# Key units moved up among the cross stage's first scores, the norm moved back, and the second batch's zeros of values moved from one stage's beginning into the end of the one before

## The chip, the cores and the metric

The kernel runs on the 8 cores of one Trainium2 chip. Each core computes 2 of the 16 batches, and the cores exchange nothing. The metric is the device time of one execution in microseconds, that of the slowest core. A core has five engines with a queue of their own each: TensorE (PE: matrix products; PEld is its weight load), VectorE (DVE), ScalarE (ACT), GpSimd (POOL) and SyncE (SP, which issues most of the DMAs). They wait for each other through semaphores.

## What is computed

Two decoder layers on x (16 batches, 256 rows, 128 columns), with a second input ctx (16, 1601, 128). Every step is added to x and normalised; this is the part of the reference that orders them:

```
x = _layernorm(x + _L0_attn_ref(x, ...))                    # "rope": 16 heads of 8, rotary positions
x = _layernorm(x + _L0_xattn_ref(x, ctx_1024, ...))         # "wide": 16 heads of 64 over 1601 rows of ctx
x = _layernorm(x + _L0_ffn_ref(x, ...))
x = _layernorm(x + _L1_attn_ref(x, ...))                    # "chunked": 16 heads of 8 over 256 rows
x = _layernorm(x + _L1_xattn_ref(x, ctx_1024, ctx_1024, ...))  # "cross": 16 heads of 8 over 1601 rows of ctx
x = _layernorm(x + _L1_ffn_ref(x, ...))                     # eight experts, the best one for each row
```

The change lies where "chunked" ends and "cross" begins. Each of these is softmax(q k / sqrt(8)) v for each head, and the norm takes the mean and the variance over the 128 columns.

## The kernel before

Each stage is a block of the program with one instruction list for each engine; a block ends when all engines have come to its end. The four attentions come one after the other, then the experts. `attention8` writes the three attentions with heads of 8, so the chunked and the cross stage are two calls of it. It treats 4 heads at a time (a group), 4 groups to a batch, 2 batches.

All engines walk through the same list of units, and each does its own part of a unit or nothing. Units are tuples such as ("K", g, i), a key unit. What bounds the order is thus one list, and a unit moved in it moves on every engine that has a part in it. TensorE, ScalarE, VectorE and GpSimd keep in order only through semaphores. Products of units go to the shared banks 5 to 7 of PSUM by `BankPlan`, in turn; a unit begins when the one before it in its bank is freed.

The softmax subtracts row maxima, which are found ahead of the exponentials. For the cross stage and one group these are 32 chunks (4 heads, 2 halves of the queries, 4 quarters of the keys). For each chunk TensorE makes a product of 400 or 401 columns (L815) in one of three banks, and VectorE reduces it to a maximum (L839). A chunk waits until the maximum of the chunk three places before it has been taken. After the 32nd the maxima are reduced and negated (L847 to L853), turned by TensorE (L828) and added to the queries' rows (L862).

The work of the cross stage that doesn't need its input x is made beside the chunked stage: "beside" units. Two groups of key units (g = 0, 1) and all value units of its first batch are made there in the body. A key unit ("K", g, i) is: three products of up to 512 columns by TensorE (L479; the unit with i = 3 has 65 columns), two passes by ScalarE into `cross_raw` and `cross_hi` (L496, L497), and a subtraction by GpSimd into `keys` (L504). ScalarE's passes wait until the subtraction two key units earlier is done, as `cross_raw` and `cross_hi` have two places.

The end of the chunked stage is `order`, written out by hand. Ahead of it, at the end of the body's last group, stand the turning of x ("X": TensorE L624, ScalarE L657) and the first query unit. "X" waits for the norm of batch 0 (`x_ready`). In `order`: "FG", "EO", "EW" are the last head group's division by its sums, the turning of the result and the output product with the layer norm's sums (VectorE L1239 to L147); "EN" is the norm itself. For it GpSimd makes the root (`root`, L1187, on two numbers a row), and VectorE two TENSOR_SCALARs of 128 x 128 in SBUF (L1249). ("first", ch) are the 32 chunks, `q` the query units (TensorE L645, VectorE L726 and L730, then four DMAs by SyncE, L603), `late` the eight key units of groups 2 and 3.

In the body of batch 1, the last group begins on GpSimd with the root of batch 0's norm (`if g == 3 and b: root(b)`); no key unit follows it there. In `order` GpSimd has parts in the key units and in "EN" (the root of batch 1).

`set_values(k, pool, 1)` zeroes the second batch's half of the tile `values` (GpSimd MEMSET, 128 x 6656 numbers, L183) and then sets a column of ones in each head (L188). The first reader that waits for it is the cross stage's first value unit of batch 1, made in the third group of its batch 0 (L523, semaphore `values_set`). In the kernel before, it stands first in GpSimd's list of the cross stage.

Of the kernel before, what the change touches and what calls it, by code (L numbers as in the profile page):

```python
# [93 lines left out]
def spread(others, chunks, before=False):  # L94

    out, n, m = [], len(others), len(chunks)
    for i in range(max(n, 1)):
        some = chunks[i * m // max(n, 1):(i + 1) * m // max(n, 1)]
        out += some + others[i:i + 1] if before else others[i:i + 1] + some
    return out  # L100
# [81 lines left out]
def clear_values(k, b, first, end):  # L182
    k.nc.gpsimd.memset(values_of(k)[:, b, first:end], 0.0)  # L183


def set_ones(k, pool, b):
    pool.drain()
    k.nc.gpsimd.memset(values_of(k)[:, b, :, :, DH:DH + 1], 1.0).then_inc(k.values_set, 1)  # L188


def set_values(k, pool, b):
    clear_values(k, b, 0, CKT)
    set_ones(k, pool, b)
# [688 lines left out]
def attention8(k, kind, w, made, rows, beside=None, also=None, prologue_made=False, first_made=False, following=None):  # L882
# [9 lines left out]
    cross, rope, chunked = kind == "cross", kind == "rope", kind == "chunked"  # L892
# [69 lines left out]
    with ExitStack() as c:  # L962
# [29 lines left out]
        def over_batches(body):  # L992
            for b in range(NB):
                body(b, b % 2)

        with nc.Block() as block:
            @block.sync
            def _(sp):
                if rope:
                    sp.dma_start(x[:, 0], k.x_src[0].rearrange("(t p) d -> p t d", p=128)).then_inc(k.x_ld[0], 16)  # L1000
                    sp.dma_start(k.ident[:], k.ident_src).then_inc(k.const_ld, 16)
                    sp.dma_start(k.ident16[:], k.ident16_src).then_inc(k.const_ld, 16)
                if not prologue_made:
                    made.load(sp)
                if beside and beside.before_sync:
                    beside.before_sync(sp)
                for t, src in loads:
                    sp.dma_start(t[:], src).then_inc(w_ld, 16)
                if rope:
                    sp.dma_start(x[:, 1], k.x_src[1].rearrange("(t p) d -> p t d", p=128)).then_inc(k.x_ld[1], 16)  # L1010
                for b in range(int(prologue_made), NB):
                    if rope and b == 0:
                        sp.wait_ge(k.apart_set, 1)
                    if chunked and b == 1:
                        sp.wait_ge(k.apart_set, 2)
                    for g in range(made.groups):
                        made.spread(sp, b, g)
                        if also and b:
                            also.sync(sp, g)
                    if beside and beside.after_sync and b == 0:  # L1020
                        beside.after_sync(sp)
                if beside and beside.last:
                    made.wait_made(sp)
                    beside.made.load(sp)
                    sp.wait_ge(t_full, NG * STEPS)
                    for g in range(beside.made.groups):
                        beside.made.spread(sp, 0, g)
                if also:
                    for n in range(NG, 2 * NG):
                        also.sync(sp, n)  # L1030
# [152 lines left out]
            @block.gpsimd  # L1183
            def _(pool):
                def root(n):
                    pool.wait_ge(ve_ready, n)
                    nc.gpsimd.tensor_tensor(rstd[:], ve[:], minus_half[:, 0:QT], ALU.pow).then_inc(rstd_ready, 1)  # L1187

                def unit(b, u):
                    if u[0] == "beside" and beside.pool:  # L1190
                        beside.pool(pool, *u[1])
                    elif u[0] in "QK":
                        made.pool(pool, b, u)

                if rope:
                    nc.gpsimd.memset(QZ[:], 0.0).then_inc(k.apart_set, 1)
                    nc.gpsimd.memset(k.minus_half[:], -0.5)
                    pool.drain()
                if beside and beside.before_pool:
                    beside.before_pool(pool)  # L1200
                if cross:
                    set_values(k, pool, 1)
                for u in prologue:
                    unit(-1, u)

                def body(b, par):
                    for g in range(NG):
                        if g == 3 and b:
                            root(b)
                        if beside and beside.pool or b < NB - 1:  # L1210
                            for u in units(b, g):
                                unit(b, u)
                        if also:
                            also.pool(pool, b, g)
                over_batches(body)
                for u in post:
                    if u[0] == "beside":
                        unit(NB, u)
                    elif u[0] == "EN":
                        root(NB)  # L1220
# [938 lines left out]
def decoder(nc, ins, out):  # L2159
    with ExitStack() as c:  # L2160
        k = core_buffers(nc, c)
        k.x_src, k.ident_src, k.ident16_src = ins["x"], ins["ident"], ins["ident16"]

        def of(part):
            return {n[len(part) + 1:]: v for n, v in ins.items() if n.startswith(part + "_")}

        wide, cross = of("wide"), of("cross")
        chunked = attention8_operands(k, c, "chunked", of("chunked"))
        chunked_rows = attention8_rows(k, c, "chunked", chunked)
        with ExitStack() as cw:  # L2170
            context = wide_context(k, cw, wide, ins["ctx"])
            operands = wide_operands(k, cw, wide, context, chunked)

            def load_context(act):
                context.load_weights(act)
                context.load(act, 0)

            turned = [("C", i) for i in range(4)]
            made = mixed([("K", p, i, 0) for p in range(4) for i in range(4)], [("V", half, t, 0) for half in range(2) for t in range(CKT)])
            made = [(-1, u) for u in [("W",)] + turned + made]  # L2180
            made[NEXT_CONTEXT_AT:NEXT_CONTEXT_AT] = [(0, u) for u in turned + [("Z",)]]
            with ExitStack() as cr:
                operands8 = attention8_operands(k, cr, "rope", of("rope"))
                attention8(k, "rope", of("rope"), operands8, attention8_rows(k, cr, "rope", operands8), beside=Beside(
                    "wide", made, operands, early=20, last=[(-1, ("X",))] + [(-1, ("Q", p)) for p in range(3)],
                    before_act=load_context, before_pool=operands.set_queries, after_sync=context.load_next))
            wide_attention(k, wide, operands, chunked, chunked_rows)

        context = cross_context(k, c, cross)
        made = [(-1, u) for u in [("W",)] + [("K", g, i) for g in range(2) for i in range(4)] + [("V", i) for i in range(4)]]  # L2190
        late = [("beside", (-1, ("K", g, i))) for g in range(2, NG) for i in range(4)]
        operands = attention8_operands(k, c, "cross", cross, context)
        cross_rows = attention8_rows(k, c, "cross", operands)
        x_turned, q = ("beside", (-1, ("X",))), [("beside", (-1, ("Q", g))) for g in range(NG)]
        chunks = [("first", ch) for ch in range(cross_rows.CA)]
        order = [("FG", 0), q[1], ("EO",), q[2], ("EW",)] + chunks[:6] + [("EN",)]
        order += spread(late[:3], chunks[6:14]) + [q[3]] + spread(late[3:], chunks[14:])
        following = Following(cross_rows, order + [("turn", "cross", ("MT", 3))], early=[x_turned, q[0]])
        attention8(k, "chunked", of("chunked"), chunked, chunked_rows, prologue_made=True, first_made=True, following=following, beside=Beside(
            "cross", made, operands, last=[(-1, ("X",))] + [(-1, ("Q", g)) for g in range(NG)],  # L2200
            before_sync=context.load_weights))
        weights = expert_weights(k, c, of("moe"))
        attention8(k, "cross", cross, operands, cross_rows, prologue_made=True, first_made=True, also=weights)
        experts(k, out, weights)
# [138 lines left out]
```

## Time and profile before

| what | value |
|---|---|
| time, median of 3 runs | 862.93 us (862.35 to 863.67) |
| the profiled execution | 864.03 us |
| its span, slowest core (6) | 862.2 us |
| the other cores' spans | 852.7 to 859.6 us |
| TensorE (PE) busy | 736.4 us, 85% of the span |
| VectorE (DVE) busy | 640.6 us, 74% |
| ScalarE (ACT) busy | 483.3 us, 56% |
| GpSimd (POOL) busy | 412.7 us, 48% |

The span runs from a core's first instruction to its last; the execution's time has 1.8 us around that. Busy shares are means over the whole span, over stages with different limits. The chunked stage's end and the cross stage's first scores take some 30 us of it (579 to 611 us), and only there does the change act.

### The profile page before, as it was taken

What the parts mean: (1) busy time and instruction counts of PE and PEld (TensorE: products, weight loads), DVE (VectorE), ACT (ScalarE), POOL (GpSimd) and SP (SyncE); (2) the same over time, 40 slices, a digit from 0 to 9 for tenths busy, and PEclk for the clock granted to TensorE, in tenths of its full rate; (3) what the DMA queues carried; (4) which work ended last, traced back from release to release, by engine and by line L of the source; (5) the groups of instructions that cost most, each with busy time, mean ns of one, the idle gap of its engine ahead of it and who ended that gap; (6) DMA issues with size and microseconds to landing.
All of it is one profiled execution on the core that took longest, in us unless ns stands there. A gap on an engine that the chain in (4) does not pass through costs nothing. (4 is left out here: it accounts for less than half of the span.)

```text
span 862.2 us, 16125 instructions; the slowest of 8 cores (852.7 to 862.2 us)
## 1 busy us (share of the span) xinstructions
PE 736.4 (85%) x5684; PEld 361.9 (42%) x5684; DVE 640.6 (74%) x1359; ACT 483.3 (56%) x910; POOL 412.7 (48%) x358
## 2 busy tenths in 40 slices
PE   1777875888888999999978996886799999999896
PEld 1433431344444555655545664442233333332443
DVE  2667867678888888788887777887887888881445
ACT  1235671345556666566654421663477777676785
POOL 4713350466666666576667682522432226300463
PEclk9979996899999999999999996998899999998899
DMA  6010104000000000000001001100010002000000
GB/s 183 10 41 7 32 1 113 1 20 20 20 20 20 21 20 21 20 20 21 20 2 29 12 15 39 26 2 13 2 33 29 29 29 72 28 2 1 1 1 13
DMA packets 20045, 21.69 MB, mean 25 GB/s; under 512 B 5076, under 2 KB 14038, under 8 KB 19966
## 3 DMA queue, kind: packets, MB, share of 16 engines
q1 hardware_dynamic: 18048, 18.81, 8.2%
q10 hardware_dynamic: 1918, 1.87, 0.8%
q8 instruction: 45, 0.74, 0.4%
q14 instruction: 34, 0.28, 0.1%
HBM read 12.27 MB, written 0.26 MB: 15 GB/s over the span
## 5 line engine op out<-in xcount | busy, mean ns | idle before, releaser
L1661 POOL TENSOR_TENSOR wide_acc<-wide_acc,exps 128x512 f32<-128x512 f32 (+1 forms) x164 | 209.8, 1279 | 88.3 <-ACT exps L1612 75.7
L1142 ACT ACTIVATE exps<-banks 128x512 f32<-128x512 f32 (+1 forms) x272 | 154.1, 597 | 91.0 <-PE banks L1041 89.1
L1612 ACT ACTIVATE exps<-banks 128x512 f32<-128x512 f32 (+1 forms) x208 | 122.2, 597 | 118.0 <-PE banks L1492 107.6
L1700 DVE TENSOR_REDUCE wide_mpart<-banks 128x1 f32<-128x400 f32 (+1 forms) x256 | 138.2, 571 | 47.5 <-PE banks L1470 35.9
L839 DVE TENSOR_REDUCE cross_mpart<-banks 128x1 f32<-128x400 f32 (+1 forms) x256 | 132.6, 568 | 28.3 <-PE banks L815 24.6
L1470 PE MATMUL banks<-keys,wide_Q 128*128 128x400 f16 (+1 forms) x256 | 84.9, 354 | 31.6 <-DVE wide_mpart L1700 23.1
L1504 PE MATMUL banks<-exps,values 128*64 128x256 f32 (+1 forms) x832 | 111.8, 393 | 0.0
L1491 PE MATMUL banks<-wide_Q,keys 128*128 128x256 f16 (+1 forms) x416 | 102.9, 275 | 0.7 <-DVEq L1719 0.7
L1492 PE MATMUL banks<-wide_Q,wide_whole 128*128 128x256 f16 (+1 forms) x416 | 102.6, 275 | 0.0
L329 ACT ACTIVATE keys<-banks 64x512 f16<-64x512 f32 (+1 forms) x128 | 64.0, 500 | 46.6 <-PE banks L301 45.4
L815 PE MATMUL banks<-keys,queries_apart 128*128 128x400 f16 (+1 forms) x256 | 79.7, 348 | 8.2 <-DVE cross_mpart L839 5.9
L1041 PE MATMUL banks<-queries_apart,keys 128*128 128x512 f16 (+1 forms) x208 | 79.8, 392 | 6.0 <-ACT exps L1142 2.3
L353 DVE TENSOR_TENSOR keys<-banks,keys 64x512 f16<-64x512 f32 (+1 forms) x128 | 73.4, 574 | 13.7 <-ACTq L330 9.8
L504 POOL TENSOR_TENSOR keys<-cross_raw,cross_hi 128x512 f16<-128x512 f32 (+1 forms) x32 | 30.2, 946 | 97.2 <-ACT cross_hi L497 97.0
L1054 PE MATMUL banks<-exps,values 128*32 128x256 f32 (+1 forms) x832 | 68.6, 403 | 0.0
L1504 PEld LDWEIGHTS banks<-exps,values 128*64 128x64 f32 (+1 forms) x832 | 51.5, 137 | 36.7 <-issue 18.7
L1470 PEld LDWEIGHTS banks<-keys,wide_Q 128*128 128x128 f16 x256 | 23.5, 98 | 85.7 <-DVE wide_mpart L1700 57.1
L310 PE MATMUL banks<-wide_wv_parts,contextT 128*128 128x512 f16 (+1 forms) x156 | 43.5, 390 | 9.8 <-DVEq L1234 3.3
L1491 PEld LDWEIGHTS banks<-wide_Q,keys 128*128 128x128 f16 (+1 forms) x416 | 41.4, 100 | 19.0 <-ACT exps L1612 3.5
L815 PEld LDWEIGHTS banks<-keys,queries_apart 128*128 128x128 f16 x256 | 22.8, 99 | 60.9 <-DVE cross_mpart L839 46.3
L1492 PEld LDWEIGHTS banks<-wide_Q,wide_whole 128*128 128x128 f16 (+1 forms) x416 | 41.5, 100 | 16.1 <-issue 0.5
L333 ACT ACTIVATE values<-banks 128x512 f32<-128x512 f32 (+1 forms) x52 | 30.9, 595 | 27.7 <-PE banks L310 27.4
(243 smaller groups left out, 1132.3 us busy)
## 6 DMA issues: line engine op xcount, KB each, us to landing
wide_whole<-keys SPq DMA_DIRECT2D x32, 200.1 KB, 3.1
moe_whole<-in_moe_w SPq DMA_DIRECT2D x16, 256.0 KB, 3.1
wide_whole<-in_ctx ACTq DMA_DIRECT2D x1, 768.0 KB
wide_whole<-in_ctx SPq DMA_DIRECT2D x1, 768.0 KB
wide_whole<-in_wide_wk ACTq DMA_DIRECT2D x1, 512.0 KB, 6.2
wide_whole<-in_wide_wv ACTq DMA_DIRECT2D x1, 512.0 KB, 7.6
queries_apart<-room SPq DMA_DIRECT2D x32, 16.0 KB, 1.8
room<-in_wide_wq SPq DMA_DIRECT2D x1, 512.0 KB, 3.3
```

The lines of the kernel that those rows point to most:

```text
L353: nc.vector.tensor_tensor(K1[o, u[1] % 4, i, a:z], M(b, u)[r, 0:z - a], K1[r, u[1] % 4, i, a:z], ALU.subtract)
L815: last = nc.tensor.matmul(out[:, 0:z - a], QZ[:, par, 4 * g + j, t * 128:t * 128 + 128], KO[:, par, g, a:z], start=True, stop=True, skip_g ...
L839: nc.vector.tensor_reduce(mpart[:, t, j, part:part + 1], k.ps[:, score_banks[ch % AB], 0:cuts[part + 1] - cuts[part]], AX.X, ALU.max).then ...
L1041: nc.tensor.matmul(psB[0:kn[kt], i], KO[:, par, g, kt * 128:kt * 128 + kn[kt]], QZ[:, par, 4 * g + 2 * i:4 * g + 2 * i + 2, :], start=True ...
L1142: nc.scalar.activation(P[0:kn[kt], (g * STEPS + s) % 8].rearrange("p j q -> p (j q)"), psB[0:kn[kt], s % 2], ACT.Exp, scale=SCALE).then_in ...
L1470: nc.tensor.matmul(k.ps[:, SCORE_BANKS[ch % AB], 0:z - a], Q1[:, p % 4, i, t * 128:t * 128 + 128], K1[:, p % 4, i, a:z], start=True, stop= ...
L1491: nc.tensor.matmul(out, K1[:, p % 4, i, ks], Q1[:, p % 4, i, :], start=True, stop=False, skip_group_check=True)
L1492: last = nc.tensor.matmul(out, K2[:, p % 2, i, ks], Q2[:, p % 4, i, :], start=False, stop=True, skip_group_check=True)
L1504: last = nc.tensor.matmul(psO[i * DQ:(i + 1) * DQ, 0:S], V[0:kn[t], t, (2 * p + i) * DQ:(2 * p + i + 1) * DQ], P[0:kn[t], (p * KT + t) % 8 ...
L1612: nc.scalar.activation(P[0:kn[t], (p * KT + t) % 8].rearrange("k i q -> k (i q)"), psB[0:kn[t], (p * KT + t) % 2], ACT.Exp, scale=SCALE).t ...
L1661: nc.gpsimd.tensor_tensor(out[0:kn[t]], out[0:kn[t]], exps_of(p, t)[0:kn[t]], ALU.add).then_inc(p_summed, 1)
L1700: nc.vector.tensor_reduce(mpart[:, t, 1 - i, part:part + 1], k.ps[:, SCORE_BANKS[ch % AB], 0:cuts[part + 1] - cuts[part]], AX.X, ALU.max). ...
```

## The change

The zeros and ones of the second batch's values leave the cross stage's beginning and are set by GpSimd in the chunked stage, behind its body and ahead of its part in `order`. In `order` the first three key units of groups 2 and 3 move up: two of them stand behind the third chunk (before: one behind the 6th chunk and the norm, one behind the 8th chunk), the third behind the 6th (before: the 11th). The norm moves from behind the 6th chunk to behind the 10th, and the fourth query unit from behind the 14th to behind the norm. The other five key units are spread over the remaining 22 chunks instead of over the last 18. The sequence of units that take a bank is the same in both.

```diff
@@ attention8, GpSimd
-                if cross:
-                    set_values(k, pool, 1)
                 for u in prologue:
                     unit(-1, u)
...
                 over_batches(body)
+                if chunked:
+                    set_values(k, pool, 1)
                 for u in post:
                     if u[0] == "beside":
                         unit(NB, u)
@@ decoder
-        order = [("FG", 0), q[1], ("EO",), q[2], ("EW",)] + chunks[:6] + [("EN",)]
-        order += spread(late[:3], chunks[6:14]) + [q[3]] + spread(late[3:], chunks[14:])
+        order = [("FG", 0), q[1], ("EO",), q[2], ("EW",)] + chunks[:3] + late[:2] + chunks[3:6] + late[2:3] + chunks[6:10]
+        order += [("EN",), q[3]] + spread(late[3:], chunks[10:])
```

`spread(late, chunks)` places the key units evenly, each ahead of its share of the chunks: before, K, 2 chunks, K, 3, K, 3, then the query unit, then K, 3, K, 4, K, 3, K, 4, K, 4. After: K, 4 chunks, K, 4, K, 5, K, 4, K, 5 behind the query unit.

## Rows read from the trace of the kernel before

**Rows 1.** The page's first line.
```profile
span 862.2 us, 16125 instructions; the slowest of 8 cores (852.7 to 862.2 us)
```
**Rows 2.** The list of cores: span and mean granted clock.
```profile
core 0: 859.6 us, clock 0.960
...
core 6: 862.2 us, clock 0.951
```
**Rows 3.** Timeline, core 6, VectorE: start, length, operation, count [idle time before, releaser].
```profile
589.23 2.97 DVE L839 TENSOR_REDUCE cross_mpart<-banks 128x1 f32<-128x400 f32 x6
592.12 0.59 DVE L1249 TENSOR_SCALAR x<-chunked_y,chunked_mv,chunked_rstd 128x128 f32<-128x128 f32 x2
...
594.93 1.54 DVE L839 TENSOR_REDUCE cross_mpart<-banks 128x1 f32<-128x400 f32 x3 [0.89 <-PE banks L815]
...
598.21 0.54 DVE L726 TENSOR_SCALAR cross_hi<-banks,cross_bq,cross_lo 128x256 f16<-128x256 f32 x1
599.17 0.48 DVE L730 SCALAR_TENSOR_TENSOR cross_QC<-banks,cross_bq,cross_hi 128x256 f16<-128x256 f32 x1 [0.43 <-issue]
599.79 8.75 DVE L839 TENSOR_REDUCE cross_mpart<-banks 128x1 f32<-128x400 f32 x18
```
**Rows 4.** Timeline, core 7, VectorE: its maxima behind the norm.
```profile
589.00 4.02 DVE L839 TENSOR_REDUCE cross_mpart<-banks 128x1 f32<-128x400 f32 x8 [0.27 <-PE banks L815]
```
**Rows 5.** Timeline, core 6, TensorE, from the turning of x.
```profile
579.83 0.44 PE L624 MATMUL banks<-identity,x 128*128 128x128 f32 x2
...
586.49 0.68 PE L815 MATMUL banks<-keys,queries_apart 128*128 128x400 f16 x3 [0.19 <-DMA queries_apart<-cross_QC]
589.85 1.48 PE L815 MATMUL banks<-keys,queries_apart 128*128 128x401 f16 x3 [2.69 <-DVE cross_mpart L839]
591.12 1.49 PE L479 MATMUL banks<-contextT,cross_wk_parts 128*128 128x512 f16 x3
...
603.49 0.81 PE L479 MATMUL banks<-contextT,cross_wk_parts 128*128 128x512 f16 x3
```
**Rows 6.** Windows, core 6: length, busy of PE, PEld, DVE, ACT, POOL, clock, DMA.
```profile
579.80:586.50 6.70, 4.09 (x25) 2.25 (x26) 3.78 (x12) 1.22 (x4) 0.00 (x0) 1.00 0.04 10
589.85:596.10 6.25, 6.25 (x16) 2.30 (x17) 5.09 (x12) 2.71 (x4) 1.47 (x3) 0.50 0.03 7
```
**Rows 7.** Timeline, core 6, GpSimd.
```profile
577.44 0.69 POOL L1187 TENSOR_TENSOR chunked_rstd<-chunked_ve,minus_half 128x2 f32<-128x2 f32 x1 [6.26 <-DVE chunked_ve L147]
589.40 0.69 POOL L1187 TENSOR_TENSOR chunked_rstd<-chunked_ve,minus_half 128x2 f32<-128x2 f32 x1 [11.27 <-DVE chunked_ve L147]
594.08 1.15 POOL L504 TENSOR_TENSOR keys<-cross_raw,cross_hi 128x512 f16<-128x512 f32 x1 [3.99 <-ACT cross_hi L497]
...
611.31 5.65 POOL L183 MEMSET values<- 128x6656 f32 x1 [4.12 <-POOLq L996]
...
626.94 1.16 POOL L504 TENSOR_TENSOR keys<-cross_raw,cross_hi 128x512 f16<-128x512 f32 x1 [9.40 <-ACT cross_hi L497]
```
**Rows 8.** Timeline, core 6, VectorE: norms and a layer norm's last sum.
```profile
385.97 1.60 DVE L1751 TENSOR_SCALAR x<-wide_y,wide_mv,wide_rstd 128x128 f32<-128x128 f32 x2
...
521.59 0.39 DVE L147 TENSOR_SCALAR wide_ve<-wide_mv 128x2 f32<-128x2 f32 x1
...
579.15 0.59 DVE L1249 TENSOR_SCALAR x<-chunked_y,chunked_mv,chunked_rstd 128x128 f32<-128x128 f32 x2
```
**Rows 9.** Timeline, core 6, GpSimd, at the first two of those times.
```profile
385.96 1.26 POOL L1658 TENSOR_TENSOR wide_acc<-exps 128x512 f32<-128x512 f32 x1 [1.14 <-ACT exps L1612]
...
521.51 0.45 POOL L188 MEMSET values<- 128x208 f32 x1
```
**Rows 10.** Lines L1249 and L147 alone: shortest/median/longest in ns, first and last start.
```profile
L1249 DVE TENSOR_SCALAR x<-chunked_y,chunked_mv,chunked_rstd x4: 336/339/340, 579.2 to 592.4; 128x128 f32<-128x128 f32 x4
L147 DVE TENSOR_SCALAR chunked_ve<-chunked_mv x2: 169/169/169, 577.2 to 589.2; 128x2 f32<-128x2 f32 x2
```
**Rows 11.** Timeline, core 6, ScalarE: a key unit's second pass.
```profile
593.23 0.77 ACT L497 ACTIVATE cross_hi<-banks,cross_lob,cross_lo 128x512 f16<-128x512 f32 x1
```

## The prediction, made before the changed kernel ran

> **What bounds the kernel now.** The page comes first, for the span [rows 1], then the list of cores: the slowest, core 6, ends 2.6 us behind the next [rows 2], so what is priced here must hold on every core to move the time, and is priced on core 6. Then the timeline of VectorE around the edit. In the end of the chunked stage VectorE works through 32 row maxima of the cross stage's first scores, from 589.23 to 608.54 (599.79 + 8.75). Packed, one comes every 0.48 us (18 in 8.75, the last lasting 0.57) [rows 3]. This engine sets the end of the stage: the last maximum releases the transposes, and then the block ends. The reader is to see that it loses little there: 0.27 us ahead of the 7th maximum on core 7 [rows 4], 0.89 ahead of the 9th on core 6 [rows 3], and 0.43 inside the fourth query unit.
>
> Why it loses: TensorE stands still for 2.69 us while VectorE does the layer norm's sums, and its granted clock then falls to the lower of its two levels, 1.2 of 2.4 GHz [rows 5, 6]. A key unit of three products takes 1.49 us there instead of 0.81 [rows 5], longer than the two maxima that are in stock.
>
> Last, GpSimd's queue: it rests 11.27 us ahead of the norm's second root at 589.40, 3.99 us ahead of the first late key unit, and has 9.40 us of rest behind the zeros that open the cross stage at 611.31 [rows 7]. That long hole is where the change puts the zeros.
>
> **The zeros, where they leave.** 5.65 us and a short fill of ones go from the cross stage's beginning. GpSimd then rests until 626.94 [rows 7], so nothing waits for them and nothing is gained: 0. The values themselves are wanted only by the value units two query groups later.
>
> **The zeros, where they go.** GpSimd's last work in the chunked body is the root of batch 0, ending at 578.13 (577.44 + 0.69). The zeros stand right behind it, 578.13 to 583.78, and the ones behind those to about 584.35. The next work of GpSimd is not due before 589.3. By GpSimd alone they are hidden.
>
> But the root's reader is batch 0's norm on VectorE, two TENSOR_SCALARs at 579.15 of 0.34 us each [rows 8, 10]. It cannot start before the root and stands behind two other units, so the zeros always start first, by about 1 us. What happens when such an instruction meets a running GpSimd instruction is in the trace twice. The same operation of the wide stage started at 385.97 beside a GpSimd sum of 1.26 us, and the pair took 1.60 instead of 0.59, ending 0.35 behind the sum's end [rows 8, 9]. And a TENSOR_SCALAR on two numbers, 0.17 us otherwise, took 0.39 at 521.59 beside a fill of ones that ran from 521.51 to 521.96: it ended 0.02 behind it [rows 8 to 10]. The second shows that a fill, which only writes, holds VectorE up too. Neither row shows a fill of 5 us.
>
> I take it that the wait lasts until the fill ends. The pair then ends at 583.78 + 0.35 = 584.13 instead of 579.74: **+4.4 us**. From below 0 (a long fill might let VectorE through between its parts); from above +4.9, if the ones get in between the two. A gain is excluded, as nothing waits for the zeros earlier.
>
> The Trainium skill, "SBUF — State Buffer", Who interferes with whom, has it that VectorE's two-port modes and GpSimd exclude each other, and the one that issues first keeps the shared ports for its whole instruction. By that the wait is the fill's remaining 4.6 us (583.78 less 579.15), as I take it; by the shortest row it would be 0.2.
>
> Does the wait reach the end? TensorE turns x at 579.83 [rows 5], on the norm just done at 579.74. Behind it in TensorE's queue stand the last weighing, the query units, the end of the last head group and all first scores; ScalarE and VectorE follow those. No other work is due, so all of it moves by the 4.4 us.
>
> **TensorE's clock in that hole.** TensorE has nothing from 579.8 to about 584.2, 4.4 us; after 2.69 us the clock fell [rows 5, 6]. It then stayed low for 6.25 us after the work came back. From x's turning to the last output product TensorE is busy 4.09 us at full clock [rows 6]; at half, each piece grows by up to 0.84 of itself (1.49 / 0.81). From below 0, from above 4.09 x 0.84 = 3.4 us. About half of these products stand on the chain (the rest lie beside VectorE's work), and the low clock should cover about half of the stretch: 3.4 / 4 = **+0.8 us**.
>
> **The new order of first scores.** The times are those of before; all move together by the 5.2 us above. Two key units now fill the hole of 2.69 us behind the first three chunks [rows 5]. That would keep the clock up and take away VectorE's 0.27 and 0.89. But the norm is moved past three key units not on VectorE alone: GpSimd runs the same list, so its root is queued behind the three key subtractions. Step by step:
> - The third key unit stands behind the 6th chunk, and that waits for the third maximum, 589.23 + 0.48 x 2 + 0.57 = 590.76. It starts at 590.97 and ends at 591.8 (0.82).
> - ScalarE's two passes take 1.4 us behind a key unit's end (592.61 to 594.00) [rows 5, 11]: 593.2. GpSimd's subtraction is 1.15 [rows 7]: 594.4. The root, 0.69 [rows 7], ends at 595.2.
> - VectorE's ten maxima end at 594.13 (589.23 + 9 x 0.48 + 0.57). It then waits for the root, 1.1 us. In the kernel before, the root was done at 590.09 and the norm at 592.12 waited for nothing [rows 3, 7].
> - Norm and gap 0.7, fourth query unit 1.6 (598.21 to 599.79, its 0.43 in it) [rows 3]: 597.5. The other 22 maxima take 21 x 0.48 + 0.57 = 10.7: 608.2, against 608.54. So −0.3 us, if the clock stays.
> - It should not stay. Chunks 11 to 13 are out by 594.5, and the 14th has no bank before the 11th maximum ends at 598.1: TensorE rests 3.6 us, longer than the 2.69 that brought the clock down. The next key unit then stands between chunks at half clock: the 14th chunk issues at 598.2, the unit from 598.5 to 599.8, the 15th chunk is in its bank at 600.3, and VectorE has been free since 599.5. That is 0.9 us with the next wait, and as much again at the key unit after it, if the clock is still low. I take one and a half: +1.3.
> - GpSimd's next key piece (0.3) lies ready behind the root and meets the norm: +0.2.
>
> Sum on core 6: −0.3 + 1.3 + 0.2 = **+1.2 us**; from below −1.6 (all waits gone: 0.27, 0.89, 0.43), from above +2.8 (clock down from the first chunk on, +0.8 at the third key unit, two full waits later). A core that lost only 0.27 before [rows 4] would lose about 2. The fourth query unit's copies go out two us earlier and nothing waits for them: 0.
>
> **Sum.** 4.4 + 0.8 + 1.2 = +6.4 us. The profiled execution took 864.03 (its span is 862.2, with 1.8 around it), so it would become 870.4. The median of the runs, 862.93, lies 1.1 below it: **869.3 us**, +0.74%. What a measurement of this kernel can tell from no change is about 0.2%, 1.7 us.
>
> **The rivals.**
> - The fill doesn't hold VectorE (or lets it through in pieces). For it: neither row shows a long fill. Against it: the fill of ones did. Then the first two terms go and +1.2 stays: 864.1 us, no measurable change. The same page of the Trainium skill says that an instruction of VectorE with one SBUF input, outside the two-port modes, does not contend; the 1.60 us at 385.97 speaks against counting this one there.
> - The other side, faster: no hold, and the two key units in the hole keep TensorE's clock up through all 32 maxima. The place is the 2.69 us hole, the price the 0.27, 0.89 and 0.43: −1.6, so 861.3 us. It decides itself where the root ends: it would have to be done by 594.1, 1.1 us before the queue order allows. That order speaks against it.
> - The clock stays low: down in the hole of 4.4 us and again behind the norm, on the slowest core. 4.9 + 1.9 + 2.8 = +9.6: 872.5 us. For it: the low clock lasted 6.25 us; against it: on core 7 it cost one wait of 0.27.
>
> **How the numbers follow.** Forecast 0.68 (867.5 to 871.2), low clock 0.14, no hold 0.13, the other side 0.05. The range is 864.0 to 872.0: it leaves out the fast case, half of the cases without a hold that lie below 864.1, and about half of the low clock case. Slower by over 0.2%: 0.68 + 0.14 and a little of the case without a hold (864.7 and up), 0.85. Same: 0.11. Faster: 0.04, as the fast case reaches 0.2% only if it gains all.
>
> **What would show it.** In the profile after: the zeros at about 578 on GpSimd, and beside them the first norm TENSOR_SCALAR on VectorE with a mean far above 0.34 us, ending with the zeros; TensorE's turning of x some 4.4 us later behind the rows ahead of it, with that much idle time; the granted clock half somewhere from 582 to 590; the second root behind three key subtractions instead of ahead of them, and VectorE waiting for it some 1.1 us behind the tenth maximum; the maxima behind the fourth query unit no longer packed. If the norm keeps its 0.34 us beside the zeros, the forecast is wrong, and the time lies near 864. If the norm doesn't wait for the root, the third term is wrong.

## The result, and the profile after

The changed kernel takes 867.80 us (median of 4 runs, 866.88 to 870.34) against 862.69 (862.35 to 863.67): a ratio of 1.0062, with a 95% interval of 1.0047 to 1.0077. That is some 5.1 us slower (867.80 less 862.69). Its profiled execution took 868.61 us. These are its page's first lines, and two rows of its list of cores:

```profile
span 866.8 us, 16125 instructions; the slowest of 8 cores (860.2 to 866.8 us)
...
PE 739.6 (85%) x5684; PEld 363.4 (42%) x5684; DVE 644.9 (74%) x1359; ACT 483.8 (56%) x910; POOL 412.3 (48%) x358
```
```profile
core 6: 860.7 us, clock 0.956
core 7: 866.8 us, clock 0.947
```

The number of instructions is the same as before [rows 1]. VectorE's busy time grew from 640.6 to 644.9 us with no instruction more, so something on it became longer. The slowest core is now core 7, not core 6 [rows 2]; the readings below are of core 7.

To see where the time went, I cut the edit's neighbourhood in two. S1 runs from the layer norm's last sum of batch 0 (L147) to that of batch 1; S2 runs on to the reduction of the row maxima (L847). First GpSimd, in the timeline of core 7 (start, length, operation, idle time ahead and what ended it):

```profile
575.22 0.69 POOL L1187 TENSOR_TENSOR chunked_rstd<-chunked_ve,minus_half 128x2 f32<-128x2 f32 x1 [6.24 <-DVE chunked_ve L147]
575.86 5.64 POOL L183 MEMSET values<- 128x6656 f32 x1
...
594.23 2.40 POOL L504 TENSOR_TENSOR keys<-cross_raw,cross_hi 128x512 f16<-128x512 f32 x2 [12.15 <-ACT cross_hi L497]
...
598.16 0.70 POOL L1187 TENSOR_TENSOR chunked_rstd<-chunked_ve,minus_half 128x2 f32<-128x2 f32 x1
```

The zeros stand right behind batch 0's root, and the second root now stands behind three key subtractions, while before it had the queue to itself [rows 7]. VectorE beside it:

```profile
574.97 0.17 DVE L147 TENSOR_SCALAR chunked_ve<-chunked_mv 128x2 f32<-128x2 f32 x1
576.93 4.71 DVE L1249 TENSOR_SCALAR x<-chunked_y,chunked_mv,chunked_rstd 128x128 f32<-128x128 f32 x2
...
592.92 0.17 DVE L147 TENSOR_SCALAR chunked_ve<-chunked_mv 128x2 f32<-128x2 f32 x1
593.00 4.90 DVE L839 TENSOR_REDUCE cross_mpart<-banks 128x1 f32<-128x400 f32 x10
598.89 0.60 DVE L1249 TENSOR_SCALAR x<-chunked_y,chunked_mv,chunked_rstd 128x128 f32<-128x128 f32 x2 [1.00 <-POOL chunked_rstd L1187]
...
603.65 2.02 DVE L839 TENSOR_REDUCE cross_mpart<-banks 128x1 f32<-128x400 f32 x4 [0.78 <-PE banks L815]
606.45 6.83 DVE L839 TENSOR_REDUCE cross_mpart<-banks 128x1 f32<-128x400 f32 x14 [0.78 <-PE banks L815]
```

The reader is to see three things. The pair of norm instructions that took 0.59 us [rows 8] takes 4.71 and ends at 581.64, 0.14 behind the end of the zeros (575.86 + 5.64 = 581.50); the view counts all of it as busy, and these 4.12 us (4.71 − 0.59) are nearly all of VectorE's extra 4.3. The second norm waits 1.00 us for its root. And behind it the maxima wait twice for 0.78 us; core 6 before waited 0.89 once [rows 3], with two shorter waits around it (0.27 and 0.29 in the same view). TensorE's row of the timeline and its windows (length, busy time of PE, PEld, DVE, ACT and POOL, granted clock, DMA):

```profile
581.73 0.69 PE L624 MATMUL banks<-identity,x 128*128 128x128 f32 x2 [4.15 <-DVEq L1251]
...
601.49 0.51 PE L815 MATMUL banks<-keys,queries_apart 128*128 128x400 f16 x1 [3.20 <-DVE cross_mpart L839]
601.79 1.49 PE L479 MATMUL banks<-contextT,cross_wk_parts 128*128 128x512 f16 x3
```
```profile
581.70:593.00 11.30, 9.62 (x32) 4.81 (x33) 5.94 (x21) 1.36 (x4) 0.38 (x1) 0.50 0.06 15
594.00:600.00 6.00, 3.77 (x18) 1.51 (x17) 4.88 (x12) 3.39 (x7) 4.39 (x5) 1.00 0.00 1
601.50:607.00 5.50, 5.50 (x14) 1.76 (x14) 3.94 (x9) 2.24 (x4) 1.15 (x1) 0.50 0.05 13
```

TensorE stands still for 4.15 us behind the held norm, and then works for the whole of S1's rest at the lower clock, 0.50 from 581.70 to 593.00. Before, the same stretch ran at 1.00 [rows 6]. It stands still again for 3.20 us behind the 13th chunk, the clock falls again, and a key unit takes 1.49 us.

From slowest core to slowest core the span grew by 4.6 us (862.2 to 866.8), and four pieces make it up: S1 took 17.95 us instead of 11.96 (+5.99), S2 20.46 instead of 19.49 (+0.97), core 7 came to the stage 2.22 us earlier (574.97) than core 6 had before (577.19; 577.2 in [rows 10]), and the rest behind the maxima was 0.14 shorter. The +5.99 of S1 are again two: 4.12 in the pair (4.71 − 0.59), and 1.87 between the pair's end and the second L147 (9.41 us before, 11.28 after).

### The profile page after: what moved, and what is told of

It reads as the page before. It is cut to its first block and busy times, and to the rows that moved or that the text cites. A ratio compares the mean times of both kernels' runs of the same rounds, so it can differ in the third digit from the quotient of the medians.

```text
span 866.8 us, 16125 instructions; the slowest of 8 cores (860.2 to 866.8 us)
## 1 busy us (share of the span) xinstructions
PE 739.6 (85%) x5684; PEld 363.4 (42%) x5684; DVE 644.9 (74%) x1359; ACT 483.8 (56%) x910; POOL 412.3 (48%) x358
## 3 DMA queue, kind: packets, MB, share of 16 engines
q1 hardware_dynamic: 18048, 18.81, 8.0%
q10 hardware_dynamic: 1918, 1.87, 0.8%
```

## The experiments

The theory: the zeros hold the norm for the rest of their length (S1), the hole that this opens takes TensorE's clock down, which lengthens the rest of S1, and the new order delays the maxima through the root (S2). The rivals: the fill's own time or place in GpSimd's queue counts, not the norm's form; the 1.87 us are something else than the clock; the order, not the zeros, makes the kernel slow.

Times and stages together, in us. S1 and S2 are means over the 8 cores of the profiled execution, the last two columns are means over the runs that the ratio rests on. e1 to e4 ran on one chip and e5 to e8 on another, each beside runs of the kernel before. The first row is the profiled execution of the kernel before, and the row "after" is from the runs of the section above, so its spans stand beside neither of the two rows "before".

| kernel | S1 | S2 | ratio to before, 95% | mean core's span | slowest core's span |
|---|---|---|---|---|---|
| before, profiled | 11.97 | 18.78 | | | |
| before, beside e1 to e4 | | | | 856.36 | 859.63 |
| before, beside e5 to e8 | | | | 856.62 | 860.45 |
| after | 17.95 | 19.91 | 1.0062 [1.0047, 1.0077] | 863.88 | 866.40 |
| e1, zeros alone | 17.95 | 18.98 | 1.0058 [1.0037, 1.0080] | 862.20 | 864.94 |
| e2, order alone | 11.96 | 20.12 | 1.0009 [0.9995, 1.0022] | 857.71 | 860.30 |
| e3, zeros behind the norm | 11.96 | 18.56 | 1.0004 [0.9992, 1.0016] | 856.68 | 860.43 |
| e4, order with the root first | 11.96 | 18.54 | 0.9981 [0.9968, 0.9994] | 856.00 | 858.00 |
| e5, zeros in 13 pieces | 12.4 or 18.4 | 18.89 | 1.0050 [1.0028, 1.0072] | 859.90 | 864.07 |
| e6, norm in another form | 12.33 | 18.85 | 1.0008 [0.9996, 1.0021] | 858.16 | 860.95 |
| e7, products in the hole | 16.58 | 18.57 | 1.0108 [1.0087, 1.0129] | 866.06 | 869.12 |
| e8, key units apart | 11.96 | 18.81 | 0.9983 [0.9970, 0.9995] | 856.68 | 858.77 |

S2 is from one execution of each kernel, and it varies: with the order of before it is 18.56 to 18.98 (before, e1, e3, e5, e6, e7), as the wait of 0.89 us [rows 3] or one like it comes on some cores and not on others. Differences of up to some 0.4 us in S2 are not read.

**The zeros alone** (e1): the order of before, and the zeros moved.

```diff
-                if cross:
-                    set_values(k, pool, 1)
...
                 over_batches(body)
+                if chunked:
+                    set_values(k, pool, 1)
```

> The order of the kernel before, and only the zeros and ones of the second batch's values moved into the chunked stage's end. Theory (the fill holds VectorE's norm, and TensorE's clock falls in the hole): the pair of norm instructions takes about 4.7 us instead of 0.59, the stretch from batch 0's last layer norm sum to batch 1's grows by about 6.0 us (4.1 of hold and 1.9 of low clock) and the first scores stay near their 18.1 to 19.5 us; the time is 862.7 + 5 to 6 = 868.2 us (867.2 to 869.2). Rival (the new order is what costs, the zeros are hidden): no change, 862 to 863.7 us.

S1 came out at 17.95 us on all cores, exactly that of the whole change, and S2 is within 0.2 of before; the ratio is 1.0058. Two rows of the timeline of its slowest core, 3, GpSimd's and VectorE's:

```profile
577.78 5.64 POOL L183 MEMSET values<- 128x6656 f32 x1
...
578.87 4.71 DVE L1249 TENSOR_SCALAR x<-chunked_y,chunked_mv,chunked_rstd 128x128 f32<-128x128 f32 x2
```

The pair again ends at the end of the fill (583.58 beside 583.42). The zeros are nearly all of the loss.

**The order alone** (e2): only the two lines of `order`.

> The zeros stay at the cross stage's beginning, and only the order of first scores is the new one. Theory (GpSimd's root is queued behind three key subtractions): VectorE waits 1.0 us for it behind the tenth maximum, TensorE rests over 3 us there and its clock falls, one or two waits of 0.8 us follow; the first scores, from batch 1's last sum to the reduction of the maxima, take 19.6 to 20.5 us against 18.1 to 19.5, and the time is 862.7 + 1.2 = 863.9 us (863 to 865). Rival (the key units in the hole pay, the order is a gain and the zeros alone ate it): 861.3 us.

S1 is that of before (11.96), S2 is 20.12 instead of 18.78. VectorE on core 7:

```profile
593.12 0.60 DVE L1249 TENSOR_SCALAR x<-chunked_y,chunked_mv,chunked_rstd 128x128 f32<-128x128 f32 x2 [0.99 <-POOL chunked_rstd L1187]
...
597.88 2.02 DVE L839 TENSOR_REDUCE cross_mpart<-banks 128x1 f32<-128x400 f32 x4 [0.78 <-PE banks L815]
```

The wait for the root and the waits behind it are there without the zeros. The order costs 1.34 us in S2 (1.1 to 1.6 against the range above), and the mean core's span is 1.35 longer (857.71 against 856.36). The slowest core's is 0.67 longer, and the time cannot be told from that of before (1.0009, the interval holds 1), nor from one that has the whole 1.35 us, some 0.16% (the interval holds 1.0016 too). So the loss is shown in the stage and in the mean core; how much of it reaches the metric is not shown.

**The zeros, but behind the norm** (e3): e1, and GpSimd waits until x is ready.

```diff
+                if chunked:
+                    pool.wait_ge(x_ready, 1)
+                    set_values(k, pool, 1)
```

> As the first (old order, zeros in the chunked stage's end), but GpSimd waits for batch 0's norm to be done before it sets the zeros. Theory (the cost is the meeting of the fill with the norm's two instructions, nothing else): the zeros run from about 580 to 586 us beside instructions that read PSUM, none of them is longer than before, and the time is that of the kernel before, 862.7 us (862 to 863.7). Rival (a long fill slows VectorE or the stage wherever it stands there): 864 us or more, with longer query or layer norm instructions beside it.

Core 6, VectorE's norm and next product of it, then GpSimd's zeros:

```profile
579.45 0.59 DVE L1250 TENSOR_SCALAR x<-chunked_y,chunked_mv,chunked_rstd 128x128 f32<-128x128 f32 x2
...
581.86 0.54 DVE L726 TENSOR_SCALAR cross_hi<-banks,cross_bq,cross_lo 128x256 f16<-128x256 f32 x1 [0.94 <-PE banks L645]
...
580.13 5.65 POOL L183 MEMSET values<- 128x6656 f32 x1 [1.70 <-DVEq L1252]
```

The same 5.65 us of zeros, set after a wait of 1.70, cost nothing that can be measured: S1 is 11.96, the ratio 1.0004. The VectorE work that lies beside them there (at 581.86: a TENSOR_SCALAR that reads `banks`, TensorE's accumulators) keeps its 0.54 us [rows 3]. So it is neither the length of the fill nor GpSimd's queue, but what it meets; and taking the zeros out of the cross stage gains nothing, as the whole time shows no gain.

**The norm in another form** (e6): e1, and the chunked stage's norm as two TENSOR_TENSORs, each reading two operands of SBUF.

```diff
+                        if chunked:
+                            nc.vector.tensor_tensor(y[:], y[:], mv[:, :, 0:1].to_broadcast([128, QT, 128]), ALU.subtract)
+                            dve.drain()
+                            nc.vector.tensor_tensor(x[:, be], y[:], rstd[:].unsqueeze(2).to_broadcast([128, QT, 128]), ALU.mult)
...
```

> The order of the kernel before and the one long fill in the chunked stage's end, but the chunked stage's norms are made by two TENSOR_TENSORs of 128 x 256 (less the mean, times the root, both spread over the columns) instead of two TENSOR_SCALARs. Theory (it is the form with one operand in SBUF and a number for each row that the fill holds; the one with two operands in SBUF is not held by a fill, which reads nothing): the two take 0.43 us each as the same form does elsewhere, the stretch between the layer norm sums is 12.4 us, and the time about 0.7 us above the kernel before, for the longer form. Rival (a fill holds whatever VectorE reads from and writes to SBUF alone): the first of the two takes 4.5 us, the stretch is 18 us or more and the time 5 us above.

Core 0, GpSimd and VectorE:

```profile
572.91 5.65 POOL L183 MEMSET values<- 128x6656 f32 x1
...
574.00 0.41 DVE L1249 TENSOR_TENSOR chunked_y<-chunked_y,chunked_mv 128x256 f32<-128x256 f32 x1
574.48 0.43 DVE L1251 TENSOR_TENSOR x<-chunked_y,chunked_rstd 128x256 f32<-128x256 f32 x1
```

Here the zeros stand where the change puts them, and the norm goes straight through beside them: 0.41 and 0.43 us. S1 is 12.33, 0.37 over before, most of it the longer form itself (0.91 from start to end against 0.59). The ratio is 1.0008; the mean core's span is 1.54 longer, more than the two norms' forms explain, and the rest of that is open. S1 separates the cause from everything else in the move: the same fill, at the same place, in the same queue, holds one form of VectorE's instruction and not the other.

**The zeros in 13 pieces** (e5): e1, with a fill of 512 elements for each key tile.

```diff
+                if chunked:
+                    for t in range(CKT):
+                        clear_values(k, 1, t, t + 1)
+                    set_ones(k, pool, 1)
```

> The order of the kernel before and the zeros in the chunked stage's end ahead of the norm, as in the run with the zeros alone, but set by 13 fills of 128 x 512 numbers instead of one of 128 x 6656. Theory (a norm instruction waits for the end of the fill that is running, not for the end of all zeros): the pair takes 0.9 to 1.5 us instead of 4.71, TensorE's hole stays under 1.2 us and its clock up, the stretch between the two layer norm sums is 12.3 to 13 us, and the time about 0.5 us above the kernel before. Rival (VectorE waits as long as GpSimd has fills to do): the pair takes 4.5 us or more, the stretch 17.9 us and the time 5 us above, as with one fill.

Core 0 and core 1, GpSimd and VectorE:

```profile
575.64 6.13 POOL L183 MEMSET values<- 128x512 f32 x13
...
576.72 5.20 DVE L1251 TENSOR_SCALAR x<-chunked_y,chunked_mv,chunked_rstd 128x128 f32<-128x128 f32 x2
```
```profile
574.60 6.26 POOL L183 MEMSET values<- 128x512 f32 x13
...
575.68 0.98 DVE L1251 TENSOR_SCALAR x<-chunked_y,chunked_mv,chunked_rstd 128x128 f32<-128x128 f32 x2
```

Both outcomes came, in one execution. On all eight cores the norm met the third piece, 0.15 us after its start. On three (0, 3 and 7) the pair took 5.18 to 5.20 us and ended 0.15 behind the last of the 13. On five it took 0.98 to 0.99. There VectorE was let in, but not simply behind the running piece: on cores 4 to 6 the pair's first instruction ended 0.08 behind the third piece and the second 0.08 behind the fourth, on cores 1 and 2 both ended behind the fourth. The piece that followed VectorE's instruction took 0.59 to 0.67 us instead of 0.52, so GpSimd was held up in its turn. S1 is 12.4 us on the five cores and 18.4 on the three. The time follows the held cores: 1.0050. That a hold lasts for one instruction is thus half of the story; where the next fill stands ready, it may go on. What decides on which cores is open, since the queue, the instructions and the moment of meeting are the same on all.

**Products in the hole** (e7): e1, and 18 products with unused results on TensorE ahead of its wait for x.

```diff
+                            pe.wait_ge(rows.s_free, NB * NG * CA)
+                            for _ in range(18):
+                                nc.tensor.matmul(k.ps[:, 0], KO[:, 0, 0, 0:128], k.cT[:, 0, 0, 0:BANK], start=True, stop=True, skip_group_check=True)
```

> As the run with the zeros alone, but TensorE makes 18 products of 512 columns (3.9 us at the full clock, results unused) in the hole, ahead of its wait for the norm. Theory (6.0 us of stretch are 4.1 of hold and 1.9 of TensorE's low clock behind the hole): the pair of norm instructions still takes 4.71 us, the clock stays up behind it, and the stretch between the sums takes 17.95 less 1.9 = 16.1 us; the time is 1.9 us under the run with the zeros alone. Rival (the 1.9 us come from the order of waits behind the hold, not from the clock): the stretch stays at 17.9 us.

The timeline of TensorE on core 0, and two windows of it:

```profile
128.00 4.06 PE L1087 MATMUL banks<-contextT,room 128*128 128x512 f16 x18
...
581.79 4.06 PE L1087 MATMUL banks<-contextT,room 128*128 128x512 f16 x18
586.00 0.44 PE L624 MATMUL banks<-identity,x 128*128 128x128 f32 x2 [0.16 <-DVEq L1254]
```
```profile
586.00:591.00 5.00, 2.93 (x18) 1.33 (x18) 2.96 (x11) 1.11 (x3) 0.37 (x1) 1.00 0.03 6
591.00:593.20 2.20, 1.87 (x6) 1.63 (x7) 0.82 (x2) 0.04 (x1) 0.00 (x0) 0.57 0.10 23
```

The unit also occurs at the end of an earlier stage, so the 4 us of products ran a second time at 128.00 us and shifted everything behind it; the whole time of this run therefore says nothing on the question, and only S1 is read. There the pair was still held (4.71), but S1 fell from 17.95 to 16.58: 1.37 of the 1.87 us that I had put down to the clock came back. The turning of x took 0.44 instead of 0.69, and the clock stayed at 1.00 to 591. It fell again before S1's end (0.57 in 591.00 to 593.20), and the missing 0.5 us lie there. TensorE's last two groups ahead of the first scores, here and on core 6 of the kernel before:

```profile
591.33 1.22 PE L645 MATMUL banks<-cross_xT,cross_wq 128*128 128x256 f32 x2 [0.71 <-DVE cross_QC L730]
592.35 1.06 PE L1078 MATMUL banks<-chunked_wo,chunked_OT 128*128 128x128 f32 x4
```
```profile
585.15 0.70 PE L645 MATMUL banks<-cross_xT,cross_wq 128*128 128x256 f32 x2 [0.71 <-DVE cross_QC L730]
585.69 0.61 PE L1078 MATMUL banks<-chunked_wo,chunked_OT 128*128 128x128 f32 x4
```

Up to the first of them both kernels keep step: it starts 5.33 us behind the turning of x here (591.33 less 586.00) and 5.32 before (585.15 less 579.83 [rows 5]). From there on the lower clock shows in the length of both groups. That they cost the stage its 0.5 us is read from the rows, not tested. Why the clock fell here and stayed up before, with the same waits in front, is open.

**The order with the root first** (e4): e2, and GpSimd runs the norm's root ahead of the key units of the same list.

```diff
-                for u in post:
+                for u in sorted(post, key=lambda u: u[0] != "EN"):
```

> The new order and the zeros where they were before, but GpSimd makes the root of batch 1 ahead of its part in the late key units. Theory: the norm behind the tenth maximum no longer waits, TensorE's rest there shrinks from 3.2 to about 2 us, the clock falls on fewer cores; the first scores take 17.5 to 18.6 us, and the time is 1 us under the kernel before, 861.7 us (860.5 to 863). Rival (the wait for the root only covers another one; the low clock comes anyway): as with the new order alone, 863 to 865 us.

Core 0, GpSimd's root and key subtractions, VectorE's first maxima, norm and last maxima:

```profile
587.99 0.69 POOL L1187 TENSOR_TENSOR chunked_rstd<-chunked_ve,minus_half 128x2 f32<-128x2 f32 x1 [11.26 <-DVE chunked_ve L147]
588.64 2.27 POOL L504 TENSOR_TENSOR keys<-cross_raw,cross_hi 128x512 f16<-128x512 f32 x2
591.86 1.43 POOL L504 TENSOR_TENSOR keys<-cross_raw,cross_hi 128x512 f16<-128x512 f32 x2 [0.95 <-ACT cross_hi L497]
```
```profile
587.81 4.89 DVE L839 TENSOR_REDUCE cross_mpart<-banks 128x1 f32<-128x400 f32 x10
592.63 0.74 DVE L1249 TENSOR_SCALAR x<-chunked_y,chunked_mv,chunked_rstd 128x128 f32<-128x128 f32 x2
...
597.52 8.75 DVE L839 TENSOR_REDUCE cross_mpart<-banks 128x1 f32<-128x400 f32 x18 [0.78 <-PE banks L815]
```

The norm follows the tenth maximum at once and takes 0.74 us, now that it meets a running key subtraction. S2 is 18.54, against 20.12 in e2: the root's place in GpSimd's queue was 1.58 us of S2, more than the 1.34 that the order had cost. It did not take all waits away: one of 0.78 us among the last maxima is left on six of the eight cores, one is split in two on core 1, and core 2 alone has none. This version beats both kernels, though by little: 0.9981 [0.9968, 0.9994], some 1.6 us. That is not shown to be stage time. S2 is 0.24 shorter than before, within what it varies by, and the mean core 0.36, while the slowest core is 1.63 shorter (858.00 against 859.63): the cores lie closer together (4.4 us apart instead of 6.3).

**Key units apart** (e8): e3 and e4 together, and a fourth key unit ahead of the norm and a fifth behind the query unit, so that TensorE has no long rest there.

```diff
+        order += late[3:4] + [("EN",), q[3], late[4]] + chunks[10:20] + late[5:6] + chunks[20:24] + late[6:7] + chunks[24:28]
+        order += late[7:8] + chunks[28:]
```

> A kernel to beat both: the zeros in the chunked stage's end but behind batch 0's norm, GpSimd's root of batch 1 ahead of its key subtractions, and the new order with the short fourth key unit ahead of the norm, the next one right behind the fourth query unit (in TensorE's rest), and the remaining three from the 21st chunk on, where the clock should be up again. Theory (the one wait of 0.78 us that was left on seven cores of the run with the root first comes from a key unit at low clock between chunks): no wait among the 32 maxima on most cores, 17.0 to 17.8 us for the first scores against 18.6, and a time of 1.5 to 2.5 us under the kernel before. Rival (with fewer products between the chunks the clock stays low longer, and the wait comes at the later key unit): 18.3 to 18.7 us, as with the root first.

Core 2, TensorE and VectorE:

```profile
594.44 3.40 PE L815 MATMUL banks<-keys,queries_apart 128*128 128x400 f16 x7 [1.56 <-DVE cross_mpart L839]
597.64 1.48 PE L479 MATMUL banks<-contextT,cross_wk_parts 128*128 128x512 f16 x3
```
```profile
599.50 5.99 DVE L839 TENSOR_REDUCE cross_mpart<-banks 128x1 f32<-128x400 f32 x12 [0.78 <-PE banks L815]
```

Three windows of TensorE there, its rest, the seven chunks behind it and the key unit:

```profile
592.88:594.44 1.56, 0.01 (x1) 0.00 (x0) 1.35 (x4) 0.89 (x2) 0.59 (x1) 1.00 0.00 0
594.44:597.60 3.16, 2.33 (x7) 0.70 (x8) 3.16 (x7) 0.00 (x0) 0.56 (x1) 0.93 0.10 23
597.64:599.12 1.48, 1.48 (x5) 0.59 (x4) 1.08 (x3) 0.00 (x0) 0.00 (x0) 0.50 0.00 0
```

TensorE's rest shrank to 1.56 us (2.25 in e4's core 0, 3.20 after), and the clock stayed at 1.00 through it. It fell only behind it, toward the end of seven chunks in which TensorE was busy for 2.33 of 3.16 us, and so it was down at the next key unit all the same: 1.48 us instead of 0.81 [rows 5], with the same wait of 0.78 behind it, only later. S2 is 18.81, not the 17.0 to 17.8 forecast and no better than e4's. The wait moved with the key units. The ratio, 0.9983 [0.9970, 0.9995], is close to the forecast time and to e4's, but not by the forecast's way: the mean core's span is that of before (856.68 against 856.62), and only the slowest core's is shorter, by 1.68 us, with the cores 4.7 us apart instead of 7.1.

## Why the prediction came out right, and where its terms were off

The time forecast was 869.3 us; it is 867.80, slower as said. The steps in the prediction's order:

- **The zeros where they leave, 0.** Shown by e3: the zeros out of the cross stage and out of the way, 1.0004.
- **The hold, +4.4.** Measured 4.12. The wait does last until the fill ends, but the pair ended 0.14 behind that end, not 0.35 as beside the wide stage's sum [rows 8, 9], and the fill started 0.05 ahead of the root's recorded end. That it reaches the end of the stage is shown by e1: all of it stands in S1 on all cores. The Trainium skill, "SBUF — State Buffer", Who interferes with whom, has GpSimd and VectorE's two-port modes exclude each other, with the holder keeping the shared ports for the whole instruction, and has VectorE's form with two SBUF inputs blocked only by a GpSimd instruction that reads: the 4.71 us of the change, and the 0.41 and 0.43 of e6 beside a fill, agree with it, while e5's three cores were kept out for 13 instructions. That these TENSOR_SCALARs run in a two-port mode no row says outright; it is inferred from their being held.
- **TensorE's clock in the hole, +0.8.** This term was mis-sized: it is 1.87. The step that failed is "the low clock should cover about half of the stretch". It covered all of it, 0.50 from 581.70 to 593.00, although the work had come back at the start of that window. I had taken the 6.25 us of [rows 6] as the length of a low stretch, and nothing in that row says that one ends there. With the whole stretch at the lower clock and the other half kept, the working would have given 3.4 / 2 = 1.7. That it is the clock is shown for 1.37 of the 1.87 (e7), and for the rest it is read from the two groups of products that e7 still has at the lower clock.
- **The new order, +1.2.** Measured 0.97 from slowest to slowest core, 1.13 between the means, 1.34 alone (e2). Its parts: the wait for the root 1.00 (forecast 1.1, though its own terms, 594.4 + 0.69, end the root at 595.1 and not 595.2, which makes it 1.0), TensorE's rest 3.20 (3.6), the waits behind it 2 x 0.78 on the slowest core (1.5 x 0.9). The 0.2 for the norm beside the next key piece did not appear (0.60 after; 0.74 in e4, where it meets a longer subtraction). And the 0.43 us gap inside the fourth query unit [rows 3] was gone, which I had carried over. The traces show that it belongs to a place in VectorE's instruction list and not to the query unit: in all of before's cores, and in e1, e3, e5 and e7, it stands at VectorE's 1468th recorded instruction (counted with those that the page's busy count leaves out). In the kernel after, e2, e4 and e8 that instruction is a maximum, in e6 another one, and there no gap shows. Why that place has a gap is not shown.
- **The sum, +6.4.** The stage on the slowest core grew by 7.0 (5.99 + 0.97), 0.6 more than forecast, as the clock's 1.1 more outweighs 0.3 less in the hold and 0.2 less in the order. The time grew less than the stage, by 5.1. The forecast priced core 6 and let it stay the slowest; but core 6 had come to the stage late before, and in the execution after the slowest core came 2.2 us earlier. So two errors, a clock term too small and an arrival taken as fixed, went against each other; the nearness of 869.3 owes something to that, and that is luck. The arrivals are those of one execution of each kernel; which core is the slowest changes from run to run.

Of the rivals, the one without a hold fell (e1, e3, e6). The one on the low clock had the clock's 1.9 us of S1 right and the rest too large: its 4.9 for the hold and its 2.8 for the order were not reached. The one on the other side failed where it named its condition, the root's place: e4 meets it, with the root done at 588.68 and the norm following the tenth maximum at 592.63, and is faster by 0.2%. That this is the 1.6 us of that rival's price is luck: a wait among the maxima is left on seven cores, and S2 is not measurably shorter than before.

## What to carry to other kernels

Idle time on GpSimd is no cover for a fill while VectorE has an instruction on the critical path in a form that the fill holds up: look what the other engine runs in that very stretch, and set the fill behind it (e3) or change that instruction's form (e6). Here both only avoided the loss; neither gained on the kernel before. A unit moved in a list that several engines run moves in every engine's queue, so price the slowest helper's queue (here a root of 0.69 us behind three subtractions) before the engine that profits. A hole opened in TensorE's work can be paid twice, as it was here: once as waiting (4.12 us) and once in the clock of what comes behind it (1.87), and the second part can last for the whole stretch behind the hole.

## What the runs showed of the hardware that was not expected

- 13 fills of GpSimd one behind the other (6.13 us together) kept VectorE's pair out through all of them on 3 of 8 cores (5.20 us) and let it in behind the running one or the next on 5 (0.98 us), where a fill then took up to 0.67 us instead of 0.52, in one execution (e5).
- The granted clock stayed at the lower level for the 11.30 us behind a rest of 4.15 us, with the work back from their start. And it fell without a long rest right ahead of it: in e8 it stayed at 1.00 through a rest of 1.56 us and fell behind it, in a stretch where TensorE was busy for 2.33 of 3.16 us, so that a key unit took its length at the lower level, 1.48 us; in e7 the longest rest ahead of the fall at about 591 was 0.81 us.
- VectorE stands idle at its 1084th, 1212th, 1340th, 1468th and 1596th recorded instruction, 128 apart, released by nothing that the trace shows: on core 6 of the kernel before for 0.47, 0.50, 0.43, 0.43 and 0.43 us. In all ten kernels and on all cores the same places show it, save the 1468th where the new order or e6 puts another instruction there.
- Orders that change S2 by less than half a microsecond changed the slowest core's span by 1.6 us, as the eight cores' ends moved closer together (6.3 to 4.4 us apart in e4, 7.1 to 4.7 in e8). Which wait does that is not found.
